# A graph layer over 98 node groups on one core: the two turns of a group moved from TensorE to DMA and VectorE, the engines' orders rewritten, a second FFN accumulator in PSUM

## Chip, cores and metric

One NeuronCore of a Trainium2 chip runs the whole program. The metric is the device time of one execution in microseconds (us), as the median of three runs. TensorE is called PE here, VectorE DVE, ScalarE ACT, GpSimd POOL; SP is the engine that issues most DMAs.

## What is computed

x has 50,000 nodes of 256 features; there are 12,500 edges. With h = relu(layernorm(x)), the reference does

```python
x_src = (h @ W_src.T).reshape(n, 8, 32)            # 8 heads of 32
alpha = leaky(sum(x_src[src] * att_src[type]) + sum(x_dst[dst] * att_dst[type]))
a     = softmax of alpha over the edges of each dst, times the edge weight
out   = segment_sum(x_src[src] * a, dst) + bias     # self loops included
h1    = layernorm(out + h) * g1 + b1
ff    = gelu(h1 @ W1.T + b1f) @ W2.T + b2f          # 256 -> 1024 -> 256
x     = x + layernorm(h1 + ff) * g2 + b2
```

All in float32. Every matmul of the kernel is done as three products of float32r operands (high times high, high times low, low times high), so each operand is split into a "hi" part, rounded by ACT, and a "lo" part, the rest that DVE subtracts.

## The kernel before

Work is written out by hand for each engine, with semaphores between them. Three stages follow each other: a front over the edges (pairs of 128-edge chunks), a sum over the edges' targets, and the node groups. The change is in the last stage, but for the loading of its weights at the start.

The node stage goes through NG = 98 groups of GR = 512 nodes (TG = 4 tiles of 128). `nodes(i)` on each engine is one iteration; in it several groups are at different steps: i is in the FFN, n = i+1 is normalized, a = i+2 is turned and lifted, g = i+3 is loaded and its statistics taken, o = i-1 is finished. For a group:

- SP loads x (`load_nodes`, L475); DVE takes statistics (`input_stats`, L912 to L920), POOL the reciprocal root (`input_rstd`, L600), ACT makes h (`input_relu`, L732).
- PE turns h, so that features lie on partitions: 8 transposes of 128x128 into the PSUM tile ps_t (`turn_input`, L1371). ACT makes the hi part (L764), DVE the lo part (L1164), both from ps_t.
- PE multiplies with the lift weights (`lift_tile`, L1383, into ps_x); DVE adds the records of the edges that POOL has gathered (`lift_add`, L1145; `gather_records`, L627), and takes statistics of y (`first_stats`, L1151 to L1159); POOL makes rstd and shift (`first_rstd`, L633 and L635), ACT makes z (`first_norm`, L771).
- PE turns z as it turned h (`turn_z`, L1393, also into ps_t); ACT and DVE split it (L779, `z_rest` L1169).
- PE runs the FFN in MF = 8 pieces of 128 hidden features: `ffn1_piece` (L1346, six matmuls of 512 columns into ps_f) and `ffn2_piece` (L1361 to L1363, twelve of 256 columns into the accumulator ps_a), the second LAG = 2 pieces behind the first. Between them ACT applies gelu twice (L757, L758) and DVE makes the lo part (`act_rest`, L1211).
- POOL makes the residuals (`first_residual`, two operations, L650 and L652; `input_residual`, L645). DVE adds ps_a (`add_ffn`, L1177), takes statistics (`second_stats`), then `centre` (L1194) and `finish` (L1203), with POOL's `second_rstd` (L639) between them. SP stores the group (L518).

What sets the order is the order of the calls in each engine's `nodes(i)`, and the waits inside. Each engine runs its instructions strictly in that order. These waits matter here: FFN1's first piece waits until the lo part of z is there, each further piece until `act_rest` two pieces earlier has freed its half of ps_f; the first FFN2 piece of a group waits until `add_ffn` has read the accumulator of the group before,

```python
wait_count(pe, u_ready, 2 * i.n - 1 + t // 2)
```

and POOL's `first_residual` stands behind a wait for the end of `finish`:

```python
pool.wait_ge(out_ready, o.n + 1)
```

## Time and profile before

| what | value |
|---|---|
| median of 3 runs | 3312.78 us (3294.04 to 3314.74) |
| profiled execution | 3310.43 us |
| its span, first to last instruction | 3308.6 us |
| instructions in the span | 56922 |
| PE busy | 3025.4 us (91%) |
| DVE busy | 2216.2 us (67%) |
| ACT busy | 1804.8 us (55%) |
| POOL busy | 1726.7 us (52%) |
| HBM read, written | 146.85 MB, 78.20 MB |

The profiled execution is one more run; its time is 1.8 us more than its span and lies among the three runs. A busy share is an average over the three stages; the node stage begins some 620 us after the start. A row of the trace names an instruction by its line, engine, operation and tiles ("out<-in"); "arena" is one large tile that holds many named parts. In an order fence below, a row is a line, an operation, its tiles and shape and the semaphores that it waits for; "x4" stands for four in a row.

### The profile page before, as it was taken

What the parts mean: (1) busy time and instruction counts of PE and PEld (TensorE: products, weight loads), DVE (VectorE), ACT (ScalarE), POOL (GpSimd) and SP (SyncE); (2) the same over time, 40 slices, a digit from 0 to 9 for tenths busy, and PEclk for the clock granted to TensorE, in tenths of its full rate; (3) what the DMA queues carried; (4) which work ended last, traced back from release to release, by engine and by line L of the source; (5) the groups of instructions that cost most, each with busy time, mean ns of one, the idle gap of its engine ahead of it and who ended that gap; (6) DMA issues with size and microseconds to landing.
All of it is one profiled execution on the core that took longest, in us unless ns stands there. A gap on an engine that the chain in (4) does not pass through costs nothing.

```text
span 3308.6 us, 56922 instructions
## 1 busy us (share of the span) xinstructions
PE 3025.4 (91%) x19965; PEld 2746.3 (83%) x19965; DVE 2216.2 (67%) x6228; ACT 1804.8 (55%) x3373; POOL 1726.7 (52%) x1494
## 2 busy tenths in 40 slices
PE   4666636699999999999999999999999999999998
PEld 4656634598999999899999999899999999899997
DVE  5655566567676667777666766766777677766765
ACT  3544435455555555555555555555555555555554
POOL 5555554455555555555555555555555555555552
PEclk9888768899999999999999999999999999999999
DMA  5444336321221221221212112112222211122110
GB/s 141 98 96 96 90 102 212 92 58 58 58 58 58 58 58 58 58 58 58 58 59 59 60 59 59 58 60 61 63 62 59 58 58 58 58 58 58 58 46 26
DMA packets 86976, 228.72 MB, mean 69 GB/s; under 512 B 19353, under 2 KB 23487, under 8 KB 86692
## 3 DMA queue, kind: packets, MB, share of 16 engines
q0 software_dynamic: 31664, 78.07, 12.3%
q1 hardware_dynamic: 53803, 145.86, 12.1%
q8 instruction: 161, 2.64, 0.3%
q10 hardware_dynamic: 1225, 1.15, 0.1%
q14 instruction: 123, 1.01, 0.1%
HBM read 146.85 MB, written 78.20 MB: 68 GB/s over the span
## 4 chain that ended last, share of the span: by engine, by line
PE 74%; DVE 3%; issue 2%; ACT 2%; POOL 1%; DMA 0%; DVEq 0%; POOLq 0%; ACTq 0%
PE ps_f L1346 31%; PE ps_a L1361 11%; PE ps_a L1363 10%; PE ps_a L1362 10%; PE ps_x L1383 8%; PE ps_t L1393 2%; PE ps_t L1371 2%; DVE act_lo L1211 1%; DVE arena L1151 1%; ACT ps_f L758 1%; ACT h L732 0%; DVE n_stat L912 0%; POOL n_rstd L600 0%; ACT act_hi L757 0%; ACT arena L771 0%
## 5 line engine op out<-in xcount | busy, mean ns | idle before, releaser
L1211 DVE TENSOR_TENSOR act_lo<-ps_f,act_hi 128x512 fp32r<-128x512 f32 x784 | 539.0, 688 | 760.7 <-ACT ps_f L758 755.7
L757 ACT ACTIVATE act_hi<-ps_f,hidden_bias 128x512 fp32r<-128x512 f32 x784 | 537.2, 685 | 846.0 <-PE ps_f L1346 788.8
L1361 PE MATMUL ps_a<-ffn_hi,act_hi 128*128 128x256 f32 x3136 | 892.0, 284 | 4.6 <-DVE arena L1177 4.3
L1363 PE MATMUL ps_a<-ffn_hi,act_lo 128*128 128x256 f32 x3136 | 876.6, 280 | 0.0
L1362 PE MATMUL ps_a<-ffn_lo,act_hi 128*128 128x256 f32 x3136 | 875.0, 279 | 0.0
L1346 PE MATMUL ps_f<-zt_hi,ffn_hi 128*128 128x512 f32 x1568 | 622.9, 397 | 3.6 <-DVE act_lo L1211 1.8
L1361 PEld LDWEIGHTS ps_a<-ffn_hi,act_hi 128*128 128x128 f32 x3136 | 587.9, 187 | 43.2 <-issue 8.3
L1346 PE MATMUL ps_f<-zt_hi,ffn_lo 128*128 128x512 f32 x1568 | 619.3, 395 | 0.0
L1346 PE MATMUL ps_f<-zt_lo,ffn_hi 128*128 128x512 f32 x1568 | 619.1, 395 | 0.0
L1362 PEld LDWEIGHTS ps_a<-ffn_lo,act_hi 128*128 128x128 f32 x3136 | 589.2, 188 | 27.8
L1363 PEld LDWEIGHTS ps_a<-ffn_hi,act_lo 128*128 128x128 f32 x3136 | 588.9, 188 | 0.0
L758 ACT ACTIVATE ps_f<-ps_f,hidden_bias 128x512 f32<-128x512 f32 x784 | 510.0, 651 | 0.0
L627 POOL DMA_INDIRECT arena<-sums,node_rows x392 | 391.1, 998 | 115.1 <-issue 115.1
L633 POOL TENSOR_TENSOR arena<-arena,minus_half 128x4 f32<-128x4 f32 x98 | 98.8, 1008 | 592.6 <-DVE arena L1159 592.6
L639 POOL TENSOR_TENSOR arena<-arena,minus_half 128x4 f32<-128x4 f32 x98 | 99.8, 1018 | 497.6 <-DVE arena L1190 497.6
L1346 PEld LDWEIGHTS ps_f<-zt_hi,ffn_lo 128*128 128x128 f32 x1568 | 294.1, 188 | 73.0
L771 ACT ACTIVATE arena<-arena 128x256 f32<-128x256 f32 x392 | 203.8, 591 | 260.6 <-POOL arena L635 260.6
L1346 PEld LDWEIGHTS ps_f<-zt_hi,ffn_hi 128*128 128x128 f32 x1568 | 293.9, 187 | 43.3 <-DVE act_lo L1211 4.5
L1346 PEld LDWEIGHTS ps_f<-zt_lo,ffn_hi 128*128 128x128 f32 x1568 | 294.3, 188 | 34.9
L584 POOL DMA_INDIRECT xb<-in_x,arena x196 | 189.0, 964 | 180.0 <-ACT h L386 133.6
L650 POOL TENSOR_TENSOR arena<-arena,rows 128x1024 f32<-128x1024 f32 x98 | 234.8, 2396 | 17.1 <-DVE arena L1203 11.3
L732 ACT ACTIVATE h<-xb,n_shift,n_rstd 128x256 f32<-128x256 f32 x392 | 203.8, 591 | 68.4 <-POOL n_shift L602 68.3
(230 smaller groups left out, 5484.7 us busy)
## 6 DMA issues: line engine op xcount, KB each, us to landing
xb<-in_x SPq DMA_DIRECT2D x98, 512.0 KB, 5.9
out<-arena SPq DMA_DIRECT2D x98, 512.0 KB, 5.0
msgs<-arena SPq DMA_DIRECT2D x49, 256.0 KB
arena<-msgs SPq DMA_DIRECT2D x49, 256.0 KB, 5.1
sums<-arena SPq DMA_DIRECT2D x49, 256.0 KB
arena<-sums,node_rows POOLq DMA_INDIRECT x392
xb<-in_x,arena POOLq DMA_INDIRECT x196
arena<-in_w_t SPq DMA_DIRECT2D x2, 1024.0 KB
```

Source lines behind the costliest of these rows:

```text
L627: pool.indirect_dma_start(rec[:, g.par, t, :], None, sums, bass.IndirectOffsetOnAxis(ap=at, axis=0)).then_inc(rec_in[g.par], 16)
L650: pool.tensor_tensor(res[:, n.par], z, wide(rows[:, 1:2, :], [P, TG, D]), ALU.mult).then_inc(res_part, 1)
L732: act.activation(h[:, a.par, t, :], xb[:, node_buf(a), t, :], ACT.Relu, bias=n_shift[:, a.par, t:t + 1], scale=n_rstd[:, a.par, t:t + 1]). ...
L757: act.activation(act_hi[:, m % AB, :], ps_f[:, m % 2, :], ACT.Gelu, bias=hidden_bias[:, m:m + 1]).then_inc(act_hi_ready, 1)
L758: act.activation(ps_f[:, m % 2, :], ps_f[:, m % 2, :], ACT.Gelu, bias=hidden_bias[:, m:m + 1]).then_inc(act_f_ready, 1)
L771: ins = act.activation(z[:, t, :], y[:, t, :], ACT.Identity, bias=y_shift[:, t:t + 1], scale=y_rstd[:, t:t + 1])
L1211: dve.tensor_tensor(act_lo[:, m % AB, :], ps_f[:, m % 2, :], act_hi[:, m % AB, :].bitcast(F32), ALU.subtract).then_inc(act_lo_ready, 1)
L1346: ins = pe.matmul(ps_f[:, m % 2, :], ffn1[a][:, k, m * P:(m + 1) * P], zt[b][:, i.par, k, :], start=(j == 0), stop=(j == 3 * KC - 1))
L1361: pe.matmul(to, act_hi[:, m % AB, cols], ffn2[0][:, m, :], start=(m == 0 and t % 2 == 0), stop=False, skip_group_check=True)
L1362: pe.matmul(to, act_hi[:, m % AB, cols], ffn2[1][:, m, :], start=False, stop=False, skip_group_check=True)
L1363: ins = pe.matmul(to, act_lo[:, m % AB, cols], ffn2[0][:, m, :], start=False, stop=(m == MF - 1), skip_group_check=True)
L1383: ins = pe.matmul(to, xt[b][:, k, t * P:(t + 1) * P], lift[c][:, k, :], start=(j == 0 and t % 2 == 0), stop=(j == 3 * KC - 1), skip_group_ ...
```

## The change

The two turns of a group leave PE, except for the first groups (h of groups 0 and 1, z of group 0). SP stores h or z to DRAM (`h_rows`, `z_rows`, two buffers each), waits until it has landed, and loads it again in four quarters: quarter q goes to partitions 32q to 32q+31 and holds features 64q to 64q+63 of all 512 nodes, in runs of 64 floats. DVE turns all 32x32 blocks of such a tile with one transpose of 128x1024 (`turn`). Features so stand in another order on the partitions; the rows of W1, of the lift weights and two columns are loaded in quarters to match, and the first groups' h and z are written in that order. ps_t, now free, is the accumulator of every second group (`acc`). ACT and DVE split h and z from SBUF, 1024 columns at once, where they read ps_t in two halves. `lift_add` of a group stands at the end of the iteration that lifts it, not at the start of the next. The orders of SP, POOL, ACT and DVE are rewritten; the wait of POOL for `out_ready` is gone; SB, the message buffers of the sum stage, goes from 19 to 18.

```diff
+        def acc(i):
+
+            return ps_a if i.par == 0 else ps_t
...
+            for q in range(QS):
+                sp.dma_start(w1[quarter(q)], rows_of(w1_t, q)).then_inc(hidden_in, 16)
+                sp.dma_start(b1_col[quarter(q)], cols_of(b1, q), allow_slow_non_contiguous=True).then_inc(hidden_in, 16)
             sp.dma_start(hidden_bias[:, :], ffn_b1_cols).then_inc(hidden_in, 16)
             sp.dma_start(w2, w2_t.rearrange("(m p) n -> p m n", p=P)).then_inc(rows_in, 16)
-            sp.dma_start(w_lift, w_src_t.rearrange("(k p) n -> p k n", p=P)).then_inc(rows_in, 16)
-            sp.dma_start(g1_col, g1_cols).then_inc(rows_in, 16)
+            for q in range(QS):
+                sp.dma_start(w_lift[quarter(q)], rows_of(w_src_t, q)).then_inc(rows_in, 16)
+                sp.dma_start(g1_col[quarter(q)], cols_of(g1, q), allow_slow_non_contiguous=True).then_inc(rows_in, 16)
...
+            def quarters(n, tile, rows_n, stored_n, landed, turned, to):
+
+                wait_count(sp, landed, 64 * (n - 1))
+                sp.dma_start(rows_n[n % 2].rearrange("(t p) d -> p t d", p=P), tile).then_inc(stored_n, 16)
+                sp.wait_ge(stored_n, 16 * (n + 1))
+                wait_count(sp, turned, n)
+                for q in range(QS):
+                    sp.dma_start(to[SQ * q:SQ * q + SQ, :, :], rows_n[n % 2].rearrange("(j n) (q e) -> q n j e", n=SQ, q=QS)[q]).then_inc(landed, 16)
+
             def nodes(i):
-                g, o = i + 4, i - 1
-                if g.exists(NG):
+                g, o, n, b = i + 4, i - 1, i + 1, i + 3
+                if g.exists(NG) and g.n >= NB:
                     load_nodes(g)
+                if n.exists(NG) and n.n >= 1:
+                    sp.wait_ge(z_ready, n.n + 1)
+                    quarters(n.n - 1, z, z_rows, z_stored, z_quarters, z_turned, zq)
+                if b.exists(NG):
+                    sp.wait_ge(nh_ready, TG * b.n + TG)
+                    quarters(b.n - 2, h[:, b.par, :, :], h_rows, h_stored, h_quarters, h_turned, hq)
                 if o.exists(NG):
                     sp.wait_ge(out_ready, o.n + 1)
                     sp.dma_start(out_tiles[:, bass.ds(TG * o.n, TG), :], ob[:, o.par, :, :]).then_inc(stored[o.par], 16)
             records_stored(sp)
             load_ends(sp, 0)
-            steps(sp, nodes, 0, NG + 1, *NODE_LOOP)
+            steps(sp, nodes, -1, NG + 1, *NODE_LOOP)
```

POOL, ACT, DVE and PE:

```diff
             def nodes(i):
                 o, n, g = i - 1, i + 1, i + 3
+                if n.exists(NG) and n.n > 0:
+                    input_residual(n)
                 if n.exists(NG):
                     first_rstd(n)
-                if n.exists(NG) and n.n > 0:
-                    input_residual(n)
+                if g.exists(NG) and g.n > 2:
+                    input_rstd(g)
+                if n.exists(NG):
+                    first_residual(n)
                 if o.exists(NG):
                     second_rstd(o)
                 if g.exists(NG):
                     gather_records(g)
-                if o.exists(NG):
-                    pool.wait_ge(out_ready, o.n + 1)
-                if n.exists(NG):
-                    first_residual(n)
-                if g.exists(NG) and g.n > 2:
-                    input_rstd(g)
...
             def input_hi(a):
                 wait_count(act, lifted, TG * a.n)
+                if a.n >= 2:
+                    act.wait_ge(h_turned, a.n - 1)
+                    act.copy(xt[0][:, :, :], h_t).then_inc(nt_hi, KC)
+                    return
...
             def first_norm(n):
                 act.wait_ge(y_scaled, n.n + 1)
-                wait_count(act, zt_turned, KC * n.n)
+                wait_count(act, zt_turned, KC * min(n.n, 1))
+                wait_count(act, z_stored, 16 * (n.n - 1))
                 wait_count(act, res_part, n.n)
...
             def z_hi(n):
                 wait_count(act, f_done, MF * (n.n - 1))
+                if n.n >= 1:
+                    act.wait_ge(z_turned, n.n)
+                    act.copy(zt[0][:, n.par, :, :], z_t).then_inc(zt_hi, KC)
...
                 for m in range(MF):
-                    if m == 0 and front and a.n > 2:
-                        input_relu(a)
                     if m == 2 and norm:
                         first_norm(n)
-                    if on:
-                        gelu(i, m)
-                    if m == 2 and front and on:
+                    if m == 4 and front:
                         input_hi(a)
-                    if m == 4 and norm:
+                    if m == 6 and b.exists(NG):
+                        input_relu(b)
+                    if m == 6 and norm:
                         z_hi(n)
+                    gelu(i, m)
...
+            def turn(n, landed, of, to, turned):
+
+                dve.wait_ge(landed, 64 * (n + 1))
+                dve.transpose(to.rearrange("p k n -> p (k n)"), of.rearrange("p j (k f) -> p k j f", k=KC)).then_inc(turned, 1)
+
+            def turn_input(a):
+
+                wait_count(dve, nt_lo, KC * a.n)
+                turn(a.n - 2, h_quarters, hq, h_t, h_turned)
+
+            def turn_z(n):
+
+                wait_count(dve, zt_lo, KC * n.n)
+                turn(n.n - 1, z_quarters, zq, z_t, z_turned)
+
             def input_lo(a):
+                if a.n >= 2:
+                    dve.wait_ge(nt_hi, KC * a.n + KC)
+                    dve.tensor_tensor(xt[1][:, :, :], h_t, xt[0][:, :, :].bitcast(F32), ALU.subtract).then_inc(nt_lo, KC)
...
             def z_rest(n):
+                if n.n >= 1:
+                    dve.wait_ge(zt_hi, KC * n.n + KC)
+                    dve.tensor_tensor(zt[1][:, n.par, :, :], z_t, zt[0][:, n.par, :, :].bitcast(F32), ALU.subtract).then_inc(zt_lo, KC)
+                    return
...
                 for k in range(2):
-                    dve.tensor_tensor(u[:, 2 * k:2 * k + 2, :], ps_a[:, k, :].rearrange("p (t d) -> p t d", t=2),
+                    dve.tensor_tensor(u[:, 2 * k:2 * k + 2, :], acc(o)[:, k, :].rearrange("p (t d) -> p t d", t=2),
...
+                if norm and not on:
+                    lift_add(n)
                 if norm:
-                    lift_add(n)
+                    first_stats(n)
+                if norm and not on:
+                    z_rest(n)
+                    lift_add(a)
...
-                    first_stats(n)
+                if on and g.exists(NG):
+                    input_stats(g)
                 if on:
                     act_rest(i, 1)
                 if back:
                     add_ffn(o)
                 if on:
                     act_rest(i, 2)
-                if front and on:
-                    input_lo(a)
+                if on and front:
+                    turn_input(a)
...
+                if on and front:
+                    input_lo(a)
...
+                if on and norm:
+                    turn_z(n)
                 if back:
                     finish(o)
                 if on:
                     act_rest(i, 6)
-                if g.exists(NG) and g.n > 2:
-                    input_stats(g)
+                if on and norm:
+                    z_rest(n)
+                if on and front:
+                    lift_add(a)
                 if on:
                     act_rest(i, 7)
...
                     if m == 0 and t % 2 == 0:
-                        wait_count(pe, u_ready, 2 * i.n - 1 + t // 2)
+                        wait_count(pe, u_ready, 2 * i.n - 3 + t // 2)
                     cols = slice(t * P, (t + 1) * P)
-                    to = ps_a[:, t // 2, (t % 2) * D:(t % 2 + 1) * D]
+                    to = acc(i)[:, t // 2, (t % 2) * D:(t % 2 + 1) * D]
...
-                    if m == 4 and norm:
+                    if m == 4 and norm and not on:
                         turn_z(n, front)
-                    if m == 2 and front and on:
-                        turn_input(a)
```

On DVE the second half of an iteration stood so before, from the lo part of FFN piece 3 (L1211) to `finish` (L1203):

```order
L1211 TENSOR_TENSOR act_lo<-ps_f,act_hi 128x512 [waits act_used,act_f_ready]
L1194 SCALAR_TENSOR_TENSOR arena<-arena,rows 128x256 x4
L1211 TENSOR_TENSOR act_lo<-ps_f,act_hi 128x512 [waits act_used,act_f_ready]
L1169 TENSOR_TENSOR zt_lo<-ps_t,zt_hi 128x512 [waits zt_hi] x2
L1211 TENSOR_TENSOR act_lo<-ps_f,act_hi 128x512 [waits act_used,act_f_ready]
L1203 SCALAR_TENSOR_TENSOR arena<-arena 128x256 [waits out_step,x_res_ready,stored_1,u_scaled]
L1203 SCALAR_TENSOR_TENSOR arena<-arena 128x256 x3
```

and now, from the lo part of piece 4 (L1307); L1252 is the lo part of h, L1290 `centre`, L1237 `turn_z`, L1299 `finish`, L1261 `z_rest` and L1218 `lift_add`:

```order
L1307 TENSOR_TENSOR act_lo<-ps_f,act_hi 128x512 [waits act_used,act_f_ready]
L1252 TENSOR_TENSOR xt_lo<-arena,xt_hi 128x1024 [waits nt_hi]
L1290 SCALAR_TENSOR_TENSOR arena<-arena,rows 128x256 x4
L1307 TENSOR_TENSOR act_lo<-ps_f,act_hi 128x512 [waits act_used,act_f_ready]
L1237 STREAM_TRANSPOSE arena<-arena 128x1024 [waits z_quarters,zt_lo]
L1299 SCALAR_TENSOR_TENSOR arena<-arena 128x256 [waits out_step,x_res_ready,stored_1,u_scaled]
L1299 SCALAR_TENSOR_TENSOR arena<-arena 128x256 x3
L1307 TENSOR_TENSOR act_lo<-ps_f,act_hi 128x512 [waits act_used,act_f_ready]
L1261 TENSOR_TENSOR zt_lo<-arena,zt_hi 128x1024 [waits zt_hi]
L1218 TENSOR_TENSOR arena<-ps_x,arena 128x512 [waits z_ready,rec_in_0,lifted]
L1218 TENSOR_TENSOR arena<-ps_x,arena 128x512 [waits lifted]
L1307 TENSOR_TENSOR act_lo<-ps_f,act_hi 128x512 [waits act_used,act_f_ready]
```

The transpose of z stands ahead of `finish`, and the lo part of z has moved behind `finish` and one more FFN piece; both lo parts now have two inputs in SBUF.

On POOL an iteration stood so before, from `first_rstd` (L633) by `input_residual` (L645), `second_rstd` (L639) and the gathers to `first_residual` (L650, L652) and `input_rstd` (L600):

```order
L633 TENSOR_TENSOR arena<-arena,minus_half 128x4 [waits z_ready,y_prepared]
L635 TENSOR_TENSOR arena<-arena 128x4 [waits y_pow]
L645 TENSOR_TENSOR arena<-xb,rows 128x1024 [waits out_ready,x_in_1]
L639 TENSOR_TENSOR arena<-arena,minus_half 128x4 [waits u_prepared]
L627 DMA arena<-sums,node_rows 128x256 [waits rec_in_0,y_made]
L627 DMA arena<-sums,node_rows 128x256 x3
L650 TENSOR_TENSOR arena<-arena,rows 128x1024 [waits u_ready,z_ready,out_ready]
L652 TENSOR_TENSOR arena<-arena,rows 128x1024 [waits res_part]
L600 TENSOR_TENSOR n_rstd<-n_var,minus_half 128x4 [waits nh_ready,n_prepared]
L602 TENSOR_TENSOR n_shift<-n_mm,n_rstd 128x4 [waits n_pow]
```

and now, from the gathers (L679) of one iteration into the next, with `input_residual` L697, `first_rstd` L685, `input_rstd` L652, `first_residual` L707 and `second_rstd` L691:

```order
L679 DMA arena<-sums,node_rows 128x256 [waits rec_in_0,y_made]
L679 DMA arena<-sums,node_rows 128x256 x3
L697 TENSOR_TENSOR arena<-xb,rows 128x1024 [waits out_ready,x_in_0]
L685 TENSOR_TENSOR arena<-arena,minus_half 128x4 [waits z_ready,y_prepared]
L687 TENSOR_TENSOR arena<-arena 128x4 [waits y_pow]
L652 TENSOR_TENSOR n_rstd<-n_var,minus_half 128x4 [waits nh_ready,n_prepared]
L654 TENSOR_TENSOR n_shift<-n_mm,n_rstd 128x4 [waits n_pow]
L707 TENSOR_TENSOR arena<-arena,rows 128x1024 [waits u_ready,z_ready]
L709 TENSOR_TENSOR arena<-arena,rows 128x1024 [waits res_part]
L691 TENSOR_TENSOR arena<-arena,minus_half 128x4 [waits u_prepared]
```

`first_residual` no longer waits for `out_ready` and stands ahead of the gathers; `input_residual` has moved directly behind them.

On SP, before, an iteration was a load of x and a store of out:

```order
L475 DMA xb<-in_x 128x1024 [waits nh_ready,x_res_ready]
L518 DMA out<-arena 128x1024 [waits out_ready]
L475 DMA xb<-in_x 128x1024 [waits nh_ready,x_res_ready]
L518 DMA out<-arena 128x1024 [waits out_ready]
```

and now the stores and the quarters of z and h stand between them:

```order
L512 DMA xb<-in_x 128x1024 [waits nh_ready,x_res_ready]
L552 DMA z_rows<-arena 128x4x256 [waits z_quarters,z_ready]
L556 DMA arena<-z_rows 32x16x64 [waits z_turned,z_stored]
L556 DMA arena<-z_rows 32x16x64 x3
L552 DMA h_rows<-h 128x4x256 [waits h_quarters,nh_ready]
L556 DMA arena<-h_rows 32x16x64 [waits h_turned,h_stored]
L556 DMA arena<-h_rows 32x16x64 x3
L570 DMA out<-arena 128x1024 [waits out_ready]
```

Ahead of the load of quarters SP waits for the landing of the store, and ahead of the store of out it stands in the queue behind h.

## Rows read from the trace of the kernel before

**Rows 1.** the page, busy time of TensorE and its granted clock in 40 slices
```profile
PE 3025.4 (91%) x19965; PEld 2746.3 (83%) x19965; DVE 2216.2 (67%) x6228; ACT 1804.8 (55%) x3373; POOL 1726.7 (52%) x1494
...
PEclk9888768899999999999999999999999999999999
```

**Rows 2.** windows, the node groups: us, busy us of the engines, clock, DMA, GB/s
```profile
620.00:3300.00 2680.00, 2666.91 (x17982) 2426.46 (x17981) 1857.37 (x5143) 1531.40 (x2728) 1417.44 (x1160) 1.00 0.20 57
```

**Rows 3.** the page, shares by line of the chain that ended last
```profile
PE ps_f L1346 31%; PE ps_a L1361 11%; PE ps_a L1363 10%; PE ps_a L1362 10%; PE ps_x L1383 8%; PE ps_t L1393 2%; PE ps_t L1371 2%; DVE act_lo L1211 1%; DVE arena L1151 1%; ACT ps_f L758 1%; ACT h L732 0%; DVE n_stat L912 0%; POOL n_rstd L600 0%; ACT act_hi L757 0%; ACT arena L771 0%
```

**Rows 4.** timeline of TensorE in one group: start us, us, what
```profile
1506.61 0.40 PE L1346 MATMUL ps_f<-zt_hi,ffn_lo 128*128 128x512 f32 x1
1506.84 1.03 PE L1371 MATMUL ps_t<-ident,h 128*128 128x128 f32 x8
1507.78 0.36 PE L1361 MATMUL ps_a<-ffn_hi,act_hi 128*128 128x256 f32 x1
1507.98 0.28 PE L1362 MATMUL ps_a<-ffn_lo,act_hi 128*128 128x256 f32 x1
1508.10 0.28 PE L1363 MATMUL ps_a<-ffn_hi,act_lo 128*128 128x256 f32 x1
...
1513.49 1.04 PE L1393 MATMUL ps_t<-ident,arena 128*128 128x128 f32 x8
1514.28 0.36 PE L1361 MATMUL ps_a<-ffn_hi,act_hi 128*128 128x256 f32 x1
```

**Rows 5.** SP: two stores of out, two groups apart; landing of all 98
```profile
1493.95 0.34 SPq L518 DMA_DIRECT2D out<-arena  x1
...
1548.38 0.34 SPq L518 DMA_DIRECT2D out<-arena  x1
...
DMA to landing us min/median/max: 2.6/5.0/6.1
```

**Rows 6.** timeline of POOL and ACT in the same group
```profile
1506.53 1.01 POOL L633 TENSOR_TENSOR arena<-arena,minus_half 128x4 f32<-128x4 f32 x1 [6.14 <-DVE arena L1159]
1507.85 2.08 ACT L771 ACTIVATE arena<-arena 128x256 f32<-128x256 f32 x4 [2.38 <-POOL arena L635]
...
1513.69 0.69 ACT L757 ACTIVATE act_hi<-ps_f,hidden_bias 128x512 fp32r<-128x512 f32 x1 [0.52 <-PE ps_f L1346]
1514.27 0.65 ACT L758 ACTIVATE ps_f<-ps_f,hidden_bias 128x512 f32<-128x512 f32 x1
```

**Rows 7.** groups of VectorE, 1000 to 3000 us: busy us, mean ns | idle
```profile
L1203 DVE SCALAR_TENSOR_TENSOR arena<-arena 128x256 f32<-128x256 f32 x296 | 122.9, 475 | 0.0
...
L912 DVE BATCH_NORM_STATS2 n_stat<-xb 128x6 f32<-128x256 f32 x296 | 103.2, 411 | 0.0
...
L1164 DVE TENSOR_TENSOR xt_lo<-ps_t,xt_hi 128x512 fp32r<-128x512 f32 x146 | 93.3, 680 | 0.0
```

**Rows 8.** timeline of VectorE and POOL where the node stage begins
```profile
577.25 0.68 DVE L1119 TENSOR_TENSOR arena<-arena 128x512 f32<-128x512 f32 x1
...
578.37 2.36 POOL L645 TENSOR_TENSOR arena<-xb,rows 128x1024 f32<-128x1024 f32 x1
578.46 2.83 DVE L1119 TENSOR_TENSOR arena<-arena 128x512 f32<-128x512 f32 x1
```

**Rows 9.** groups of POOL, 1000 to 3000 us
```profile
L627 POOL DMA_INDIRECT arena<-sums,node_rows x294 | 293.8, 999 | 84.5 <-issue 84.5
...
L645 POOL TENSOR_TENSOR arena<-xb,rows 128x1024 f32<-128x1024 f32 x73 | 175.6, 2405 | 0.2 <-issue 0.2
```

**Rows 10.** DMA queues in the setup, 3 to 5.5 us: packets, MB, share
```profile
q10 hardware_dynamic: 699, 0.66, 75.5%
q1 hardware_dynamic: 414, 0.15, 32.1%
```

**Rows 11.** timeline of SP in the setup
```profile
4.09 0.46 SPq L449 DMA_DIRECT2D arena<-in_b_cols  x1
...
7.55 1.65 SPq L453 DMA_DIRECT2D arena<-in_g_cols  x1
```

More of the change, by code:

```diff
@@ L91 @@
 MB = 4
-SB = 19
+SB = 18
 SBN = 4
@@ L131, in build @@
     EMPTY = EP
-    assert D == KC * P and NT % TG == 0 and NCH % 2 == 0 and NCH < P and EP % BLOCKS == 0 and NPAIR > max(RELU2_AT, PLACE_AT[-1]) and NCH > RSTD_AT[2] and D == 2 * P
+    SQ = 32
+    QS = P // SQ
+    NQ = GR // SQ
+    assert D == KC * P and NT % TG == 0 and NCH % 2 == 0 and NCH < P and EP % BLOCKS == 0 and NPAIR > max(RELU2_AT, PLACE_AT[-1]) and NCH > RSTD_AT[2] and D == 2 * P and QS * KC * SQ == D
     sums = nc.dram_tensor("sums", (EP + P, D), F32, kind="Internal").ap()
@@ L141, in build @@
     s_weight = nc.dram_tensor("s_weight", (EP, 1), I32, kind="Internal").ap()
+    h_rows = [nc.dram_tensor(f"h_rows_{i}", (GR, D), F32, kind="Internal").ap() for i in range(2)]
+    z_rows = [nc.dram_tensor(f"z_rows_{i}", (GR, D), F32, kind="Internal").ap() for i in range(2)]
     x_tiles = x.rearrange("(p t) d -> p t d", p=P)
@@ L279, in build @@
         u_var, u_rstd = part([TG]), part([TG])
+        hq, zq = part([NQ, KC * SQ]), part([NQ, KC * SQ])
+        h_t, z_t = part([KC, GR]), part([KC, GR])
         def pb(name):
@@ L649, in first_residual @@
                 wait_count(pool, u_ready, 2 * (n.n - 1))
-                pool.tensor_tensor(res[:, n.par], z, wide(rows[:, 1:2, :], [P, TG, D]), ALU.mult).then_inc(res_part, 1)
+                if n.n == 0:
+                    for t in range(TG):
+                        ins = pool.tensor_tensor(by_quarter(res[:, n.par, t, :]), by_half(z[:, t, :]), by_quarter(rows[:, 1, :]), ALU.mult)
+                    ins.then_inc(res_part, 1)
+                else:
+                    pool.tensor_tensor(res[:, n.par], z, wide(rows[:, 1:2, :], [P, TG, D]), ALU.mult).then_inc(res_part, 1)
                 pool.wait_ge(res_part, n.n + 1)
@@ L729, in input_relu @@
                 act.wait_ge(n_scaled, a.n + 1)
-                wait_count(act, nt_turned, KC * (a.n - 1))
+                wait_count(act, nt_turned, KC * min(a.n - 1, 2))
+                wait_count(act, h_stored, 16 * (a.n - 3))
                 for t in range(TG):
-                    act.activation(h[:, a.par, t, :], xb[:, node_buf(a), t, :], ACT.Relu,
+                    to, of = h[:, a.par, t, :], xb[:, node_buf(a), t, :]
+                    act.activation(by_half(to) if a.n < 2 else to, by_quarter(of) if a.n < 2 else of, ACT.Relu,
                                    bias=n_shift[:, a.par, t:t + 1], scale=n_rstd[:, a.par, t:t + 1]).then_inc(nh_ready, 1)
@@ L767, in first_norm @@
                 act.wait_ge(y_scaled, n.n + 1)
-                wait_count(act, zt_turned, KC * n.n)
+                wait_count(act, zt_turned, KC * min(n.n, 1))
+                wait_count(act, z_stored, 16 * (n.n - 1))
                 wait_count(act, res_part, n.n)
                 for t in range(TG):
-                    ins = act.activation(z[:, t, :], y[:, t, :], ACT.Identity, bias=y_shift[:, t:t + 1],
+                    to, of = z[:, t, :], y[:, t, :]
+                    ins = act.activation(by_half(to) if n.n == 0 else to, by_quarter(of) if n.n == 0 else of, ACT.Identity, bias=y_shift[:, t:t + 1],
                                          scale=y_rstd[:, t:t + 1])
@@ L844, in ffn_scale @@
             def ffn_scale():
[L845 removed]
+                dve.wait_ge(rows_in, 16 * (7 + 2 * QS))
                 for k in range(KC):
@@ L848, in ffn_scale @@
                 dve.tensor_tensor(rows[:, 2, :], rows[:, 2, :], rows[:, 5, :], ALU.add).then_inc(setup_step, 1)
-                for k in range(KC):
-                    dve.tensor_tensor(w_lift[:, k, k * P:(k + 1) * P], w_lift[:, k, k * P:(k + 1) * P], ident[:, :], ALU.add).then_inc(setup_step, 1)
+                for q in range(QS):
+                    for k in range(KC):
+                        p, c = slice(SQ * q, SQ * q + SQ), SQ * (KC * q + k)
+                        dve.tensor_tensor(w_lift[p, k, c:c + SQ], w_lift[p, k, c:c + SQ], ident[p, p], ALU.add).then_inc(setup_step, 1)
             def ffn_lo():
@@ L1228, in nodes @@
                     act_rest(i, 2)
-                if front and on:
-                    input_lo(a)
+                if on and front:
+                    turn_input(a)
+                if on:
+                    act_rest(i, 3)
                 if back:
@@ L1233, in nodes @@
                 if on:
-                    act_rest(i, 3)
+                    act_rest(i, 4)
+                if on and front:
+                    input_lo(a)
                 if back:
@@ L1237, in nodes @@
                 if on:
-                    act_rest(i, 4)
-                if norm:
-                    z_rest(n)
-                if on:
                     act_rest(i, 5)
+                if on and norm:
+                    turn_z(n)
                 if back:
```

41 lines of the change are left out of this document (28 added, 13 removed).

## Prediction, made before the changed kernel was run

> **What bounds the kernel now.** I read the page first: PE is busy 91% of the span, and its clock row shows the slices below 9 in the first quarter only [rows 1]. The windows then separate the stages: from 620 to 3300 us, where the node groups run, PE is busy 2666.91 of 2680 us at a granted clock of 1.00 (the 2.4 GHz level), DVE 1857.37 (69%), and the DMA engines have a share of 0.20 [rows 2]. The chain of waits agrees: its shares lie on PE's lines [rows 3]. So the node stage is PE's, without gaps, and a change is worth what it takes from PE there, until another wait comes last. Two stores of out, two groups apart, stand 54.43 us apart [rows 5]: a group takes 27.2 us. 97 groups lose the turn of z and 96 of them that of h too; I count 97.
>
> **PE: what goes.** The timeline shows the eight transposes of h from 1506.84 to 1507.78 and those of z from 1513.49 to 1514.28 [rows 4]: 0.94 + 0.79 = 1.73 us. The FFN2 matmul behind a turn takes 0.20 us to the next one, where the following takes 0.12 (1507.98 to 1508.10): 0.08 more, twice. Together 1.9 us, and PE alone would need 27.2 - 1.9 = 25.3 us a group. Nothing is added on PE. The pieces that stay are six matmuls at 0.23 us, or twelve at 0.12: 1.4 us each, eight of FFN1, eight of FFN2, two pairs of lift tiles.
>
> **What must then fit into 25.3 us.** I count from the start of a group's first FFN1 matmul, pieces of 1.4 us in PE's order. FFN1 piece 1 is done at 4.2, and its gelu pair (0.58 to the second one's start, then 0.65 [rows 6]) ends at 5.65. There ACT normalizes, 2.08 us [rows 6], as POOL's root, 1.01 us, and shift are by then ready: z stands at 7.7. From here the new way: store to DRAM (S), quarters back (L), transpose on DVE (X), hi part of 1024 columns on ACT 1.05 (0.65 for 512 and up to twice that), gelu pair 1.25, lo part of the activation 0.7 [rows 7], lo part of z, twice as wide, 1.2, with 0.2 of hand-overs. The next FFN1 starts at 7.7 + S + L + X + 4.4; with X = 1.2 at 13.3 + S + L. It is in time if S + L stays below 12.0.
>
> S: the 98 stores of out, also 512 KB, landed in 2.6 to 6.1 us, median 5.0 [rows 5], where a load of x of equal size is issued behind them. z goes alone, 7 us after these: I take 4.0, bounds 2.6 and 6.1. L: nothing like runs of 256 bytes is in the stage. In the setup 414 packets of SP's queue, 362 bytes in the mean, took 32.1% of 16 engines in 2.5 us, so 31 ns each, and ACT's 699 of 944 bytes 43 ns [rows 10]. A tile is 2048 runs, 128 for each engine: 2.8 us if the 31 ns shrink with the bytes (22 ns), 4.0 at 31, 5.5 at 43. With a landing as quick as 2.6 it is 5.4, as slow as 6.1 it is 11.6; I take 2.6 + 4.0 = 6.6, as the 362-byte packets are nearest. z so lands at 7.7 + 10.6 = 18.3; by the bounds (S + L from 8.0 to 17.7) between 15.7 and 25.4. The way of h is the same, but it has some 16 us from `input_relu` to its transpose in the next group, and costs nothing; with all its bounds it would still be in time. SP's own queue: behind z's quarters it waits for h at 19, then issues out and x near 26, so before the next z at 25.3 + 7.7. No instruction on SP is late.
>
> X: no row shows a transpose on DVE. A 128x256 takes 475 ns, 128x512 680 [rows 7], 205 more for 256 columns, so 1024 columns make 1.1; two halves in a row make 1.36. I take 1.2; bounds 0.7 (as 512 columns) and 2.4 (two passes). DVE so has 69% of 27.2 = 18.8, and 2 x 1.2, 21.2 of 25.3 us. The two lo parts replace two halves each at about the same cost.
>
> **DVE and POOL in their new order.** With 0.7 for a lo part, 2.1 to 2.3 for statistics and 1.3 for an addition, DVE ends `first_stats` at 2.8, `input_stats` at 5.8, `add_ffn` at 7.8, `act_rest` 2 at 9.7 (its gelu stands behind the normalization), the turn of h at 10.9, `act_rest` 3 at 12.0, `second_stats` at 14.05, the lo part of h at 16.05, 0.8 us before PE's lift at 16.9, `centre` at 17.7, `act_rest` 5 at 18.4, the turn of z at 19.6. Each `act_rest` comes over 1 us before PE wants its half of ps_f. The first FFN2 piece would start at 7.0, before `add_ffn` ends: that wait, which the turn of h hid before, is taken away by the second accumulator, so I cost it at nothing; without it 0.8 us a group.
>
> The new collision is `finish` with POOL. Where the node stage begins, POOL's 128x1024 operation started at 578.37 and ran 2.36 us; DVE's operation with both inputs in SBUF started at 578.46 and took 2.83 us, where the one before took 0.68 [rows 8]: it ended 0.56 us after POOL. The Trainium skill, page SBUF — State Buffer, section Who interferes with whom, states that as a rule: VectorE with two SBUF inputs and GpSimd share a port, and whichever starts first holds it for its whole instruction, while a VectorE instruction with one SBUF input is not held. By that rule the transposes would run beside POOL, and only `finish`, `centre` and the two lo parts could be held; without the rule the sum below would lack its 0.4 us. Before, POOL's wait for `out_ready` kept its long operations behind `finish`. Now: `second_stats` ends at 14.05, `second_rstd` at 15.1, four gathers (999 ns, some 1.23 apart [rows 9]) at 20.0, and `input_residual`, 2.4 us, follows until 22.4. `finish` starts at 19.6: one of its four operations passes, three (0.41 apart) come after 22.4 and end at 23.7. `act_rest` 6 ends at 24.4, the lo part of z at 25.6, FFN1 starts at 25.7. So 25.7 in place of 25.3: a group falls from 27.2 to 25.7, by 1.5 us.
>
> **The rest.** SP issues 12 more DMAs in the setup, ahead of the load on which the front waits; an issue takes 0.46 to 1.65 us [rows 11], so 5.5 to 20 us of SP, part of it beside transfers that must end anyway. I take 5, bounds 0 and 20. One message buffer less: 17 loads still run ahead, nothing; a load's landing (2.6 to 6.1) if that cover were gone.
>
> Sum, against the profiled execution's 3310.4, which is 2.4 below the median of the runs: 3310.4 - 97 x 1.5 + 5 = 3170 us.
>
> **Rivals.**
> - PE's floor: `finish` slips through ahead of POOL, 25.3 us: 3310 - 184 + 5 = 3131. For it: rows 8 is one collision, and the walk misses it by 0.4 us. It is the low end of the likeliest case, whose high end is z landing 1.5 us later than I take it, with `finish` held whole: 26.2, so 3218.
> - DVE becomes the bound: X = 2.4, or the turn of z held by POOL as well. 1.2 more ahead of `second_stats` and again ahead of `finish`: with what idle DVE has in between, 26.9 us, so 3310 - 29 + 5 = 3286, no change. For it: 23.6 busy of 25.3 in strict order. Against it: a turn reads each element once, like the other operations of rows 7.
> - z comes back too late: slower. It decides from S + L = 13.9, where 13.3 + S + L passes 27.2. With S at its median 5.0 and L at 5.0 + 5.5 it is 15.5: 28.8 us a group, 3310 + 155 + 5 = 3470. For it: S + L lies at 10.6 with bounds to 17.7, and POOL's gathers use the engines at the same time. Against it: DMA share 0.20 [rows 2]. The Trainium skill, page DMA: Bandwidth & Descriptors, section Specifications, sets 512 bytes as the least for full rate, with a read-modify-write below. By that rule, estimated as doubling the 4.0, S + L would be 14.6, a group 27.9, the time 3383; no run here shows a stage with such runs. I give this rival 0.12 in all.
>
> **Chances.** Likeliest case, 3131 to 3218: 0.67. Between it and no change, from mixtures of the second rival: 0.08. No change (DVE bound): 0.13. Too late, slower: 0.12. The runs lie within 0.6%, so about 1%, 33 us, is what a measurement can tell from no change: faster 0.76, same 0.12, slower 0.12. The range leaves out the slower rival and little else: 3120 to 3290.
>
> **What would show it.** In the profile after: stores of out 25.7 us apart; `finish` with a mean well over 475 ns and starting 0.1 us before or inside `input_residual`; the DVE transpose near 1.2 us; the last quarter of z landed before `act_rest` 5 ends. Right in the time but wrong in the step: stores 25.7 apart with FFN1 waiting for an activation's lo part. The prediction is wrong if the quarters of z land over 12 us after z is made, if a transpose takes 2 us or more, or if PE's clock in the stage falls below 1.00.

## The result, and the profile after

The changed kernel takes 3143.09 us (median of 9 runs, 3123.79 to 3152.72), the kernel before 3311.28 us (median of 10): a ratio of 0.9495, 95% interval 0.9473 to 0.9517. The profiled execution took 3146.4 us, with a span of 3144.6 us, 164.0 less than the span before.

The FFN1 matmuls show where the 164 us went. First the line of `ffn1_piece` before, then after (count, ns min/median/max, start of the first and the last in us):

```profile
L1346 PE MATMUL ps_f<-zt_hi,ffn_lo x1568: 390/394/401, 626.9 to 3291.9; 128*128 128x512 f32 x196
```

```profile
L1451 PE MATMUL ps_f<-zt_hi,ffn_lo x1568: 392/397/628, 632.6 to 3129.9; 128*128 128x512 f32 x196
```

The node stage begins 5.7 us later, lasts 2497.3 instead of 2665.0 us, and the rest behind it is 2.0 us shorter: 5.7 - 167.7 - 2.0 = -164.0. Inside the stage the first group's iteration is 5.4 us longer than before (31.7 against 26.3 us between the first FFN1 matmuls of groups 0 and 1); the other 97 together give back 173 us, 1.78 each. From here on "a group" is the mean distance of first FFN1 matmuls from group 10 to 94: 27.31 us before, 25.50 after.

The page and the windows after, against [rows 1, 2] (columns as there):

```profile
PE 2863.2 (91%) x18421; PEld 2595.9 (83%) x18421; DVE 2651.5 (84%) x6234; ACT 1804.1 (57%) x3180; POOL 1796.0 (57%) x1497
...
PEclk9888777799999999999999999999999999999999
```

```profile
620.00:3100.00 2480.00, 2469.68 (x16226) 2244.64 (x16227) 2271.01 (x5100) 1515.52 (x2512) 1485.91 (x1165) 1.00 0.54 143
```

PE is still without gaps at a granted clock of 1.00, DVE has gone from 69% to 92% of the stage, the DMA share from 0.20 to 0.54. One group on TensorE, VectorE, POOL and SP (start us, us, what), against [rows 4 to 6]:

```profile
1504.61 0.50 PE L1451 MATMUL ps_f<-zt_hi,ffn_hi 128*128 128x512 f32 x1
...
1529.92 0.28 PE L1468 MATMUL ps_a<-ffn_hi,act_lo 128*128 128x256 f32 x1
1530.10 0.50 PE L1451 MATMUL ps_f<-zt_hi,ffn_hi 128*128 128x512 f32 x1
```

```profile
1522.16 0.69 DVE L1307 TENSOR_TENSOR act_lo<-ps_f,act_hi 128x512 fp32r<-128x512 f32 x1
1522.76 1.24 DVE L1237 STREAM_TRANSPOSE arena<-arena 128x1024 f32<-128x1024 f32 x1
1523.91 4.39 DVE L1299 SCALAR_TENSOR_TENSOR arena<-arena 128x256 f32<-128x256 f32 x4
1528.23 0.68 DVE L1307 TENSOR_TENSOR act_lo<-ps_f,act_hi 128x512 fp32r<-128x512 f32 x1
1528.83 1.21 DVE L1261 TENSOR_TENSOR zt_lo<-arena,zt_hi 128x1024 fp32r<-128x1024 f32 x1
```

```profile
1524.64 0.95 POOL L679 DMA_INDIRECT arena<-sums,node_rows  x1 [0.30 <-issue]
1525.61 2.40 POOL L697 TENSOR_TENSOR arena<-xb,rows 128x1024 f32<-128x1024 f32 x1
```

```profile
1512.37 0.37 SPq L552 DMA_DIRECT2D z_rows<-arena  x1
1515.29 1.91 SPq L556 DMA_DIRECT2D arena<-z_rows  x4
```

The reader is to see three things. `finish` takes 4.39 us for four operations and ends 0.3 us behind POOL's `input_residual`. The lo part of z ends at 1530.04, and PE's next FFN1 matmul starts at 1530.10, 0.18 behind the last FFN2 matmul where 0.12 is the pitch, and takes 0.1 longer. z, stored at 1512.37, is turned at 1522.76 with no wait ahead of the transpose. The line of `finish` and its neighbours from 1000 to 3000 us, against [rows 7]:

```profile
L1299 DVE SCALAR_TENSOR_TENSOR arena<-arena 128x256 f32<-128x256 f32 x312 | 334.6, 1134 | 0.0
L1237 DVE STREAM_TRANSPOSE arena<-arena 128x1024 f32<-128x1024 f32 x157 | 193.8, 1234 | 0.0
...
L1261 DVE TENSOR_TENSOR zt_lo<-arena,zt_hi 128x1024 fp32r<-128x1024 f32 x78 | 99.8, 1279 | 0.0
```

The mean of `finish` is 1134 ns, 475 before; of its four operations three take 0.44 to 0.48 us and the fourth 3.24 (medians over 98 groups; the fourth was held in 90). The theory to test: that held operation makes the lo part of z late, and costs PE the 0.16 us between 25.50 and its floor of 25.34.

### The profile page after: what moved, and what is told of

Its sections match the earlier page's. It is cut to its first block, busy times and chain, and to the rows that moved or that the text cites. A ratio compares the mean times of both kernels' runs of the same rounds, so it can differ in the third digit from the quotient of the medians.

```text
span 3144.6 us, 55295 instructions
## 1 busy us (share of the span) xinstructions
PE 2863.2 (91%) x18421; PEld 2595.9 (83%) x18421; DVE 2651.5 (84%) x6234; ACT 1804.1 (57%) x3180; POOL 1796.0 (57%) x1497
## 4 chain that ended last, share of the span: by engine, by line
PE 78%; DVE 1%; issue 1%; POOL 1%; ACT 0%; DMA 0%; DVEq 0%; POOLq 0%; ACTq 0%
PE ps_f L1451 35%; PE ps_x L1488 8%; PE ps_t L1468 6%; PE ps_a L1468 6%; PE ps_t L1466 6%; PE ps_a L1466 6%; PE ps_a L1467 6%; PE ps_t L1467 6%; POOL arena L679 0%; DVE arena L1290 0%; DVE arena L1299 0%; DVE zt_lo L1261 0%; ACT arena L834 0%; DMA arena<-sums,node_rows 0%; DVE arena L1237 0%
## 5 line engine op out<-in xcount | busy, mean ns | idle before, releaser
L1307 DVE TENSOR_TENSOR act_lo<-ps_f,act_hi 128x512 fp32r<-128x512 f32 x784 | 536.9, 685 | 160.7 <-ACT ps_f L815 149.9
L679 POOL DMA_INDIRECT arena<-sums,node_rows x392 | 450.2, 1148 | 115.3 <-issue 115.3
L1468 PE MATMUL ps_a<-ffn_hi,act_lo 128*128 128x256 f32 x1568 | 438.9, 280 | 0.0
L1466 PE MATMUL ps_a<-ffn_hi,act_hi 128*128 128x256 f32 x1568 | 438.7, 280 | 0.0
L1468 PE MATMUL ps_t<-ffn_hi,act_lo 128*128 128x256 f32 x1568 | 438.6, 280 | 0.0
L1466 PE MATMUL ps_t<-ffn_hi,act_hi 128*128 128x256 f32 x1568 | 438.4, 280 | 0.0
L1467 PE MATMUL ps_a<-ffn_lo,act_hi 128*128 128x256 f32 x1568 | 437.9, 279 | 0.0
L1467 PE MATMUL ps_t<-ffn_lo,act_hi 128*128 128x256 f32 x1568 | 437.5, 279 | 0.0
L685 POOL TENSOR_TENSOR arena<-arena,minus_half 128x4 f32<-128x4 f32 x98 | 102.6, 1047 | 583.8 <-DVE arena L1232 583.8
L1299 DVE SCALAR_TENSOR_TENSOR arena<-arena 128x256 f32<-128x256 f32 x392 | 408.7, 1104 | 0.2 <-DVE arena L1290 0.2
L1467 PEld LDWEIGHTS ps_a<-ffn_lo,act_hi 128*128 128x128 f32 x1568 | 294.9, 188 | 18.6
L1467 PEld LDWEIGHTS ps_t<-ffn_lo,act_hi 128*128 128x128 f32 x1568 | 294.3, 188 | 18.4
L1466 PEld LDWEIGHTS ps_t<-ffn_hi,act_hi 128*128 128x128 f32 x1568 | 293.8, 187 | 17.4
```

Of the source, the lines that this page charges most:

```text
L679: pool.indirect_dma_start(rec[:, g.par, t, :], None, sums, bass.IndirectOffsetOnAxis(ap=at, axis=0)).then_inc(rec_in[g.par], 16)
L685: pool.tensor_tensor(y_rstd, y_var, minus_half[:, 0:TG], ALU.pow).then_inc(y_pow, 1)
L1299: ins = dve.scalar_tensor_tensor(out=ob[:, o.par, t, :], in0=u[:, t, :], scalar=u_rstd[:, t:t + 1], in1=x_res[:, o.off % NB, t, :], op0=AL ...
L1307: dve.tensor_tensor(act_lo[:, m % AB, :], ps_f[:, m % 2, :], act_hi[:, m % AB, :].bitcast(F32), ALU.subtract).then_inc(act_lo_ready, 1)
L1466: pe.matmul(to, act_hi[:, m % AB, cols], ffn2[0][:, m, :], start=(m == 0 and t % 2 == 0), stop=False, skip_group_check=True)
L1467: pe.matmul(to, act_hi[:, m % AB, cols], ffn2[1][:, m, :], start=False, stop=False, skip_group_check=True)
```

## The experiments

"Before" was run beside each; the ratio is to it. "First FFN1" is the start of the node stage on PE in the profiled execution.

| kernel | median us | ratio (95%) | a group, us | first FFN1, us |
|---|---|---|---|---|
| e0 changed, again | 3140.07 | 0.9500 (0.9463 to 0.9537) | 25.49 | 617.1 |
| e1 residual waits | 3124.39 | 0.9442 (0.9408 to 0.9476) | 25.34 | 634.6 |
| e2 residual early | 3111.02 | 0.9421 (0.9384 to 0.9458) | 25.33 | 614.1 |
| e3 one accumulator | 3221.24 | 0.9743 (0.9711 to 0.9775) | 26.36 | 630.3 |
| e4 z late once | 3194.10 | 0.9694 (0.9637 to 0.9751) | 26.03 | 625.6 |
| e5 z late twice | 3642.78 | 1.1054 (1.0987 to 1.1121) | 30.81 | 636.4 |
| e6 the same, residual early | 3616.95 | 1.1007 (1.0955 to 1.1058) | 30.56 | 610.1 |
| e7 turns twice | 3301.04 | 1.0020 (0.9987 to 1.0054) | 27.21 | 632.8 |
| e8 the same, residual early | 3176.18 | 0.9600 (0.9562 to 0.9639) | 25.89 | 628.3 |
| e9 early, and the start | 3121.51 | 0.9438 (0.9407 to 0.9468) | 25.33 | 625.4 |
| e10 z late twice, h behind | 3627.58 | 1.0958 (1.0910 to 1.1005) | 30.48 | 631.1 |

The last column is a yardstick too: one and the same kernel began its node stage at 631.6 us in one profiled execution and at 617.1 in the next. A few us in the stages ahead can't be read from a time here; a group, the same to 0.01 us in both, can.

**The held operation.** e0 is the changed kernel as it is. e1 lets POOL wait for `finish`:

```diff
-                wait_count(pool, out_ready, n.n - NB + 1)
+                wait_count(pool, out_ready, n.n - 2)
```

e2 instead moves the residual to a place where DVE mostly reads PSUM:

```diff
-                if n.exists(NG) and n.n > 0:
-                    input_residual(n)
                 if n.exists(NG):
                     first_rstd(n)
+                if n.exists(NG) and n.n > 0:
+                    input_residual(n)
```

> The changed kernel itself, as the yardstick for the three beside it. Every theory: 3143 us within 0.3%, a group in 25.50 us, the fourth operation of finish at 3.24 us.

> POOL's input_residual waits until finish of the iteration before is done. Theory (held operation): DVE's fourth operation of finish falls from 3.24 to 0.48 us, so the lo part of z is ready some 1 us or more before PE wants it, and PE loses its 0.16 us a group: 25.50 to 25.34, over 96 groups 15 us, so 3143 to 3128 us. Rival (the held operation is off the path, and PE's 0.16 us is its own): finish falls all the same, the group stays at 25.50 and the time at 3143 us.

> input_residual stands behind first_rstd, beside DVE operations that read PSUM or one tile; no wait is added. Theory (held operation): finish at 0.48 us each, 25.34 us a group, 3128 us, as where it waits; the load of x, which waits for this residual, comes some 9 us later and still in time. Rival (PE's own 0.16 us): 25.50 us and 3143 us. If the later load of x crosses z's way to DRAM and that way mattered, the time would rise above 3143 us.

Groups of VectorE, 1000 to 3000 us, in e1 and in e2:

```profile
L1261 DVE TENSOR_TENSOR zt_lo<-arena,zt_hi 128x1024 fp32r<-128x1024 f32 x79 | 180.6, 2286 | 0.0
L1299 DVE SCALAR_TENSOR_TENSOR arena<-arena 128x256 f32<-128x256 f32 x316 | 129.0, 472 | 0.0
...
L992 DVE TENSOR_SCALAR n_var<-n_mv 128x4 f32<-128x4 f32 x79 | 13.5, 170 | 2.7
```

```profile
L1299 DVE SCALAR_TENSOR_TENSOR arena<-arena 128x256 f32<-128x256 f32 x316 | 129.3, 476 | 0.0
L1261 DVE TENSOR_TENSOR zt_lo<-arena,zt_hi 128x1024 fp32r<-128x1024 f32 x79 | 96.1, 1216 | 0.0
L992 DVE TENSOR_SCALAR n_var<-n_mv 128x4 f32<-128x4 f32 x79 | 95.8, 1212 | 2.7
```

`finish` is back at 0.47 us in both, and a group at 25.34 and 25.33, the floor of PE's own matmuls: the theory holds, and the rival (PE's own loss) falls. The collision did not vanish, it moved: in e1 the lo part of z meets the residual (2286 ns for 1216), in e2 a tiny operation of the statistics does (1212 ns for 170), and in both there is time for it. In time, e1's interval overlaps e0's, e2's just misses it; the periods say 15 us for each. e2 also gains 3 us in the first iteration, where `first_rstd` no longer stands behind the residual.

**One accumulator.** e3 returns to ps_a for every group:

```diff
-            return ps_a if i.par == 0 else ps_t
+            return ps_a
...
-                        wait_count(pe, u_ready, 2 * i.n - 3 + t // 2)
+                        wait_count(pe, u_ready, 2 * i.n - 1 + t // 2)
```

> All groups use ps_a as the accumulator again; the first FFN2 piece waits for add_ffn of the group before. Theory (the wait comes back): in the changed kernel the first FFN2 matmul of a group starts 7.1 us after its first FFN1 matmul, the first half of add_ffn ends at 7.7: 0.65 us a group more on PE, 25.50 to 26.15, over 96 groups 62 us: 3205 us. Rival (hidden: PE makes it up in the time that it would lose later at the lo part of z): at most 25.50 + 0.65 - 0.16 = 25.99, 3190 us, or nothing at all, 3143 us.

The waits of PE, 1000 to 3000 us (total us, times, longest):

```profile
PE ps_a L1466 <- DVE arena L1273: 48.1, 76, 0.9
```

The wait is there in each of 76 groups, and a group rises by 0.86 us, more than the 0.65 of the theory: the first FFN2 matmul starts 7.90 us into the group instead of 7.13, and the next tile loses 0.08 more. PE makes none of it up. So without the second accumulator half of the 1.8 us would have been given back.

**VectorE's share.** e7 makes each transpose twice; e8 does so with e2's order on POOL.

```diff
-                dve.transpose(to.rearrange("p k n -> p (k n)"), of.rearrange("p j (k f) -> p k j f", k=KC)).then_inc(turned, 1)
+                for r in range(2):
+                    dve.transpose(to.rearrange("p k n -> p (k n)"), of.rearrange("p j (k f) -> p k j f", k=KC)).then_inc(turned, 1)
+                    dve.wait_ge(turned, 2 * n + r + 1)
```

> VectorE makes each transpose twice, 1.24 us more for h and for z. Theory (held operation): VectorE makes up most of the h turn's, but finish starts inside input_residual: 27.0 us a group, 3287 us. Rival (VectorE's sum alone, 23.6 us busy of 25.5 with the held 2.8 us in it, so 20.8 + 2.5 = 23.3 us): 25.33 to 25.50 us a group, 3130 to 3143 us.

> Each transpose made twice, as in e7_turns_twice, with input_residual behind first_rstd. Theory (held operation): nothing is held now, the second z turn ends at 21.1 us from the group's first FFN1 matmul, finish, gelu and the two lo parts behind it at 25.3: 25.33 to 25.45 us a group, so 1.75 us less than e7_turns_twice, 3111 to 3123 us. Rival (VectorE is the bound once its transposes take 2.4 us): 26.5 us or more, 3220 us.

`finish` in e7, on DVE, and the residual on POOL:

```profile
1525.70 2.52 DVE L1238 STREAM_TRANSPOSE arena<-arena 128x1024 f32<-128x1024 f32 x2
1528.25 4.17 DVE L1301 SCALAR_TENSOR_TENSOR arena<-arena 128x256 f32<-128x256 f32 x4
```

```profile
1528.52 2.42 POOL L697 TENSOR_TENSOR arena<-xb,rows 128x1024 f32<-128x1024 f32 x1
```

Two transposes more cost 1.7 us a group where `finish` is held, the whole gain of the change: 27.21, as the theory had it (27.0). With the residual elsewhere they cost 0.56. That is less clean than expected (25.45 at most). Windows and waits of VectorE in e8, 1000 to 3000 us:

```profile
1000.00:3000.00 2000.00, 1993.10 (x12980) 1794.61 (x12980) 1897.42 (x4245) 1209.46 (x2008) 1170.12 (x928) 1.00 0.55 143
```

```profile
DVE act_lo L1309 <- ACT ps_f L815: 47.7, 77, 0.6
```

DVE is busy 95%, and its only long wait is 0.6 us once a group: there it is the bound, with the held statistics of e2 (1.1 us) in its sum. PE loses the 0.56 at two places: 0.33 at the lift, where it waits for the lo part of h, the rest at the next group's first FFN1 matmuls. So the rival was partly right: with the residual out of the way VectorE has some 1.9 us a group to spare (2.5 added, 0.56 lost).

**z's way to DRAM.** e4 and e5 store z once and twice more ahead of its quarters, each store waited for; the core of the edit (k = 1, 2):

```diff
+                if tile is z:
+                    for r in range(k):
+                        sp.wait_ge(stored_n, 16 * ((k + 1) * n + r + 1))
+                        sp.dma_start(rows_n[n % 2].rearrange("(t p) d -> p t d", p=P), tile).then_inc(stored_n, 16)
```

e6 is e5 with e2's order; e10 is e5 with one line in SP's `nodes`, behind z's quarters and ahead of the store of h:

```diff
+                    sp.wait_ge(z_quarters, 64 * n.n)
```

> SP stores z twice in a row, each store waited for, before it loads the quarters: z lands one store (2.9 us and the wait) later, some 3.1 us. In the changed kernel z has landed 3.7 us before VectorE turns it. Theory (the way of z has that much to spare): 25.50 us a group as before, 3143 us. Rival (z's landing is on the path): 28.6 us a group, 3440 us.

> Three stores of z: it lands some 6.2 us later, so its turn starts 2.5 us later than now. Theory (held operation): finish then comes wholly inside input_residual, waits for its end and takes 1.65 us behind it, and the lo part of z is 1.5 us later than now: 26.95 us a group, 3282 us. Rival (nothing is held there, only the chain of z counts: hi part, gelu pair, lo parts behind the turn): 26.1 us a group, 3200 us. Rival (in time all the same): 25.50 us.

> The same three stores of z, with input_residual behind first_rstd as in e2_residual_early. Theory (held operation): no operation of finish is held, the chain of z alone sets the period: 26.1 us a group, 0.8 us less than e5_z_late_twice, 3111 + 96 x 0.77 = 3185 us. Rival (the place of input_residual does not matter): the same period as e5_z_late_twice.

> Three stores of z as in e5_z_late_twice, and SP waits for z's quarters before it stores h. In e5_z_late_twice the quarters took 6.8 us from the first issue to the last landing, beside the gathers of POOL and beside h's store. Theory (h's store is what slows them): 4.5 us instead of 6.8, 28.5 us a group, 3430 us. Rival (the gathers slow them): 6 us or more, 30 us a group or more, 3580 us.

In e4 40 of 84 groups stay under 25.6 us and 32 take 26.2 to 27.0: the spare was nearly used up, not ample as the theory had it. What costs there is the held operation again. `finish` and the residual in a group of e4 of 26.7 us:

```profile
1875.24 4.48 DVE L1303 SCALAR_TENSOR_TENSOR arena<-arena 128x256 f32<-128x256 f32 x4
```

```profile
1875.82 2.42 POOL L701 TENSOR_TENSOR arena<-xb,rows 128x1024 f32<-128x1024 f32 x1
```

A later turn of z starts `finish` later, and each further one of its operations that ends behind the residual adds 0.4 us: groups take 25.5 us with one such operation (43 groups), 25.9 with two, 26.3 with three and 26.7 with all four (27 groups; medians, the residual at its usual place).

e5 was mis-forecast by 3.9 us a group and e6 by 4.5. Since they agree within 0.3, the held operation has no part in it; in e5 `finish` takes 0.48 us an operation, as it stands behind the residual by then. SP, DVE and windows in one group of e5:

```profile
1517.88 1.92 SPq L560 DMA_DIRECT2D arena<-z_rows  x4
```

```profile
1524.71 1.25 DVE L1241 STREAM_TRANSPOSE arena<-arena 128x1024 f32<-128x1024 f32 x1 [5.76 <-DMA arena<-z_rows]
```

```profile
1517.90:1524.70 6.80, 6.80 (x48) 6.29 (x47) 1.06 (x3) 1.82 (x4) 5.51 (x4) 1.00 0.96 189
```

The same stretch in the changed kernel, from the first quarter's issue on:

```profile
1515.30:1519.20 3.90, 3.90 (x27) 3.57 (x27) 2.97 (x12) 2.89 (x5) 2.97 (x3) 1.00 0.60 134
```

The quarters take 6.8 us instead of 4.3, on DMA engines busy 96% instead of 60%. Two things stand beside them there: POOL's four gathers and h's store. e10 takes away the store, and a group stays at 30.5 us, the quarters at 6.6 (median). The DMA queues while the quarters run, in one group of e10 (1535.9 to 1542.2 us) and in the changed kernel (1515.3 to 1519.2 us):

```profile
q0 software_dynamic: 163, 0.47, 43.7%
q1 hardware_dynamic: 2112, 0.52, 37.8%
```

```profile
q1 hardware_dynamic: 2112, 0.52, 59.7%
```

q1 carries the quarters' 2112 packets in both; what e10 has beside them is q0, the gathers, and one packet of instructions. So the gathers slow the quarters, by 2.3 us; no run moves the gathers themselves.

The slower quarters are not all. PE's first matmuls in that group of e5, and a window over its first 3 us (columns as in [rows 2]):

```profile
1499.35 0.80 PE L1455 MATMUL ps_f<-zt_hi,ffn_hi 128*128 128x512 f32 x1 [3.80 <-DVE zt_lo L1265]
1499.94 0.63 PE L1455 MATMUL ps_f<-zt_lo,ffn_hi 128*128 128x512 f32 x1
```

```profile
1499.40:1502.40 3.00, 3.00 (x8) 2.42 (x9) 3.00 (x7) 0.09 (x1) 0.00 (x0) 0.50 0.77 265
```

After a wait of 3.80 us PE's granted clock is 0.50 (the 1.2 GHz level) for about 3 us, and a matmul of 512 columns takes 0.63 us where it takes 0.40 at 1.00. The FFN pieces ahead of z's normalization come later by that, and z is made 9.3 us into the group instead of 7.75 (medians). From 700 to 3000 us the granted clock is 0.94 in e5 and 0.95 in e6 and e10; in e4, where PE waits at most 1.8 us for z, it is 1.00. So a group of e5 adds up, in medians: 9.3 until z is made, 9.2 for its stores, 6.7 for its quarters, 0.1 to the turn, and 5.45 from there to the next FFN1 matmul: 30.7 us of the 30.8.

**The start.** e9 is e2 with `first_rstd` of group 1 ahead of POOL's first gathers, and SP's load of `line`, for which the front waits, ahead of its wait for the rows:

```diff
-                if n.exists(NG):
+                if n.exists(NG) and n.n != 1:
                     first_rstd(n)
...
+                if n.n == 0:
+                    first_rstd(n + 1)
```

> input_residual behind first_rstd, and two edits of the start: first_rstd of group 1 stands ahead of the first gathers on POOL, and SP's load of line, for which the front waits, stands ahead of the stores that wait for the weight quarters. Theory: 25.33 us a group as in e2_residual_early; the first iteration falls from 28.49 us to some 25.4, the first front statistics come 3 us earlier: 3111 - 6 = 3105 us, a difference that the time cannot show and the trace can. Rival (the first iteration waits for z's way to DRAM, not for POOL): it stays at 28.5 us.

The waits of PE in the node stage's first part, in the changed kernel and in e9:

```profile
PE ps_f L1451 <- DVE act_lo L1307: 5.0, 2, 4.4
```

```profile
PE ps_f L1453 <- DVE act_lo L1309: 1.0, 1, 1.0
```

The first iteration falls to 23.8 us: it had waited for POOL's order, not for z's way. The other edit brought nothing to see: SP issues the load of `line` at 15.45 us instead of 25.31 (e2), but the front's first statistics start at 34.7 us, not 3 us earlier than the 29.7 of e2. In time e9 (3121.51) is not below e2 (3111.02): its node stage began 11 us later in the profiled executions, within the scatter that e0 shows. e2 has the lowest median of all, 0.9421 of before and 0.9% below the changed kernel beside it (e0).

## Why the prediction was right, and where it missed

The forecast was 3170 us (3120 to 3290), the result 3143. By its steps:

- **What PE loses.** 1.9 us a group, a floor of 25.3: the floor is 25.33 (e1, e2). Right. The base was taken from one pair of stores, 27.2; the mean over the stage is 27.31, since some groups took 28.5. That alone is 10 of the 27 us by which the forecast was too high.
- **The collision.** `finish` with `input_residual` was named as what sets the period, and e1 and e2 show it. Its course was another: the forecast had one operation pass and three follow the residual; three pass and the fourth is held, as the gathers run 1 us later than reckoned (the residual starts 21.0 us into the group, not 20.0). Both ways `finish` ends 23.7 us into the group, so that the size came out nearly right by luck: 25.50 us for 25.7, another 19 us.
- **z's way, mis-sized.** S + L was taken as 10.6, at least 8.0. z is stored in 2.9 us (lower bound 2.6) and its quarters land 4.3 us behind the first issue: 7.4 in the median, below the range. That this cost the forecast nothing is luck: z was in time with either, by 0.1 us in the forecast's walk (18.3 against 18.4), by 3.1 in the trace. The quarters' packets, of 256 bytes, took 18 ns and not the 31 of the 362-byte ones [rows 10], under the lowest of the three prices that were weighed (22).
- **Where lateness begins, missed.** The forecast had z in time up to S + L of 12.0. Since z's turn stands ahead of `finish` in DVE's order, it is 10.4 (z made at 7.75, turned at 18.16 us), and beyond it the cost comes first through `finish`: e4, with S + L at 10.4 in the median, costs 0.5 us a group, and its groups with `finish` held whole take 26.7 (the high end of the likeliest case had 26.2). The slower rival's sum, 13.3 + S + L, fits e5 but for one term: S + L is 15.9 there, which gives 29.2 us, and the rest of its 30.8, some 1.5, is PE's clock, which the forecast had only among the signs of being wrong. The rival's reason, the gathers, was named rightly; the changed kernel stays far from it, as its S + L of 7.4 is 6.5 short of the 13.9 where it would be slower than before.
- **X and DVE's load.** X 1.2, measured 1.23. For X of 2.4 the second rival gave 26.9 us; e7 gives 27.21, but 1.3 of that is the held `finish`, as e8 (25.89) shows.
- **The second accumulator.** Said to be worth 0.8 us; e3 shows 0.86.
- **The rest.** Setup +5: the stage began 5.7 us later, which is within the scatter, so that the term is neither shown nor refuted. The 5.4 us of the first iteration were not foreseen: there POOL has the residuals of group 0, the gathers and `input_residual` ahead of the `first_rstd` for which z waits.

## What to carry to other kernels

Work taken off a saturated engine pays in full only if nothing else ends later; here 1.8 of the 1.97 us came through, and the missing 0.16 lay in a neighbour that was moved, not in the new path. After a reorder, lay each long POOL operation beside the VectorE operations that run at the same time, and give it a stretch in which those read PSUM. Test how near a hidden path is to showing by lengthening it: the spare in the trace says when the cost begins, but not how steep it is. Here the late path met first a held operation, then the gathers, and at last it cost PE its clock.
